# Layer 2 of an expert network: expert results written in tile order and gathered back by token, on one Trainium2 core

## The edit

In layer 2 SP writes each `yo2` buffer to the next 128 rows of `expert_out` with a plain DMA, in tile order. The route keeps, for each token, the two positions of its results in that order (`posu`) and no longer makes `idxs`. In `C2` GpSimd issues two gathers per token tile, 44 in all, each of 128 rows of 1 KB, in place of SP's 22 plain loads. Layer 1 keeps its scatters.

```diff
-        def take_two(v, s, i):
+        def take_two(v, s, i, landed="d", n=16):
             for t in (2 * i, 2 * i + 1):
-                v.wait_ge(s[f"d{t % 4}"], s.at(f"d{t % 4}") + 16 * (t // 4) + 16)
+                s.wait(v, f"{landed}{t % 4}", n * (t // 4) + n)
...
-            def sp(self, sp):
-                after(sp, self.experts, W[3])
-                expert_rows(sp, self.st)
+            def pool(self, pool):
+                s = self.st
+                after(pool, self.route, self.experts, W[3])
+                for t in range(KT):
+                    if t >= 4:
+                        s.wait(pool, "ta", (t - 4) // 2 + 1)
+                    for a in range(2):
+                        pool.indirect_dma_start(yg2[:, t % 4, a, :], None, ys_dram[0:TILES[E1] * P, :],
+                                                bass.IndirectOffsetOnAxis(ap=posu[:, a, t:t + 1], axis=0)).then_inc(s[GATHERED[t % 4]], 16)
...
-                        take_two(v, s, i)
+                        take_two(v, s, i, "g", 32)
...
                 numbers()
+                if self.kind == "top2":
+                    v.tensor_scalar(posu[:, 0:A, :], posf[:, 0:A, :], float(J * P - 1), None, ALU.min).then_inc(s["cw"], 1)
+                    return
                 link(v.scalar_tensor_tensor(c, a, 0.0, dump[:, 0:J], ALU.is_lt, ALU.mult))
                 v.tensor_tensor(idxs[:, 0:J], a, c, ALU.add).then_inc(s["cw"], 1)
...
+                s, n = self.st, LATER.ALL
                 if self.i != 1:
+                    for j in range(self.J):
+                        s.wait(sp, "yo", j + 1)
+                        sp.dma_start(ys_dram[j * P:(j + 1) * P, :], yo2[:, j % 4, :]).then_inc(s[f"w{j % 4}"], 16)
                     return
...
-                    for j in self.tiles(q):
+                    for j in self.tiles(q) if self.i == 1 else ():
                         s.wait(pool, "yo", j + 1)
                         pool.indirect_dma_start(ys_dram[:, :], bass.IndirectOffsetOnAxis(ap=idxs[:, j:j + 1], axis=0),
                                                 yo2[:, j % 4, :], None).then_inc(s[f"sc{j % 4}"], 16)
...
-                        s.wait(v, f"sc{j % 4}", 16 * (j // 4))
+                        s.wait(v, f"{self.written}{j % 4}", 16 * (j // 4))
...
-            c2.sp(sp)
+            e2.sp(sp)
...
             e2.pool(pool)
+            c2.pool(pool)
```

More of the change, by code:

```diff
@@ L1005, in build, with __init__ @@
             SPREAD = [(c, h) for c in range(2) for h in range(HEADS)]
-            def __init__(self, experts):
-                n = 16 * (KT // 4)
-                self.st = Stage("seq", d0=n + 16, d1=n + 16, d2=n, d3=n, ta=PR, ag=PR, le=PR, rs=PR, y=PR, t=PR, xh=PR, xl=PR,
+            def __init__(self, experts, route):
+                self.st = Stage("seq", **{g: 32 * len(range(u, KT, 4)) for u, g in enumerate(GATHERED[0:4])}, ta=PR, ag=PR, le=PR, rs=PR, y=PR, t=PR, xh=PR, xl=PR,
                                 tx=PR, xe=PR, pz=2, mm=PR, hh=PR, fm=len(self.SPREAD), nn=len(self.SPREAD))
-                self.experts = experts
+                self.experts, self.route = experts, route
                 self.done = [self.st.end(n) for n in ("xl", "xe", "pz", "mm", "hh", "nn")]
-            def sp(self, sp):
-                after(sp, self.experts, W[3])
-                expert_rows(sp, self.st)
+            def pool(self, pool):
[7 more added lines that the diff above has]
+                                                bass.IndirectOffsetOnAxis(ap=posu[:, a, t:t + 1], axis=0)).then_inc(s[GATHERED[t % 4]], 16)
             def pe(self, pe):
@@ L2486, in __init__ @@
                 self.st = Stage("seq", **{f"g{u}": 16 * sum(len(self.tiles(q)) for q in range(u, Q, 3)) for u in range(3)}, t3=Q, xf=Q, hm=2 * Q, ha=2 * Q, hi=2 * Q, lo=2 * Q,
-                                ym=J, yo=J, **{f"sc{u}": 16 * len(range(u, J, 4)) for u in range(4)},
+                                ym=J, yo=J, **{f"{'sc' if i == 1 else 'w'}{u}": 16 * len(range(u, J, 4)) for u in range(4)},
                                 **(dict(rh=LATER.ALL, rl=LATER.ALL, **{f"{n}{u}": 16 * len(range(u, LATER.ALL, 4)) for n in "dw" for u in range(4)})
@@ L2490, in __init__ @@
                 self.b1, self.func, self.route = b1, func, route
-                self.done = [self.st.end(f"sc{u}") for u in range(4)]
+                self.written = "sc" if i == 1 else "w"
+                self.done = [self.st.end(f"{self.written}{u}") for u in range(4)]
                 if i == 1:
@@ L2506, in sp @@
             def sp(self, sp):
+                s, n = self.st, LATER.ALL
                 if self.i != 1:
+                    for j in range(self.J):
+                        s.wait(sp, "yo", j + 1)
+                        sp.dma_start(ys_dram[j * P:(j + 1) * P, :], yo2[:, j % 4, :]).then_inc(s[f"w{j % 4}"], 16)
                     return
-                s, n = self.st, LATER.ALL
                 after(sp, self.route)
@@ L3716, in build @@
         e2 = Experts(2, _COLS["L2_b1"], ACT.Relu, r2)
-        c2 = C2(e2)
+        c2 = C2(e2, r2)
         gat = GAT("gat", [c2, W[3]])
```

## The program it belongs to

```python
def _L2_ffn_ref(x, Wg, bg, bias, W1, b1, W2, b2):
    x_flat = x.reshape(-1, 256)
    topk_vals, topk_idx = jax.lax.top_k(x_flat @ Wg + bg + bias, 2)
    topk_w = jax.nn.softmax(topk_vals, axis=-1)
    combine = (jax.nn.one_hot(topk_idx, 8, dtype=x.dtype) * topk_w[..., None]).sum(axis=1)
    h = jax.nn.relu(jnp.einsum('td,edh->teh', x_flat, W1) + b1)
    y = jnp.einsum('teh,ehd->ted', h, W2) + b2
    return jnp.einsum('ted,te->td', y, combine).reshape(x.shape)
# x = x + _L2_ffn_ref(layernorm(x), ...)
```

## Where the time went without the edit

| what | us |
|---|---|
| time, median of 3 runs (lowest to highest) | 2132.79 (2129.72 to 2132.9) |
| the profiled execution's own time | 2132.07 |
| its span in the profile | 2130.0 |
| PE busy | 1864.8 (88%) |
| DVE busy | 1517.3 (71%) |
| ACT busy | 1129.8 (53%) |
| POOL (GpSimd) busy | 454.2 (21%) |

### One profiled run, no edit

How to read it: one execution, slowest core, us unless ns; L and a number is a source line. 1 busy time by engine, 2 the same in 40 slices (tenths; PEclk the granted TensorE clock), 3 DMA queues, 4 the chain that set the end, 5 groups by cost and what they waited for, 6 DMA issues and landing times.

```text
span 2130.0 us, 41957 instructions
## 1 busy us (share of the span) xinstructions
PE 1864.8 (88%) x15580; PEld 1262.1 (59%) x15580; DVE 1517.3 (71%) x3193; ACT 1129.8 (53%) x2228; POOL 454.2 (21%) x531
## 2 busy tenths in 40 slices
PE   6999486999999999865995899949967999999998
PEld 3788343678888888764673588837754222222344
DVE  6877655667777758875666677555666788989786
ACT  7565366634434334534784556536656435455466
POOL 0000474201100103314672111127720000002010
PEclk9999688999999999986997999959988999999999
DMA  7999355668888979965677666162232333322100
GB/s 215 341 348 356 127 147 163 215 241 297 318 320 300 332 271 357 390 237 201 198 246 258 166 179 198 40 224 88 90 110 84 115 96 114 97 79 79 56 18 36
DMA packets 236570, 412.55 MB, mean 194 GB/s; under 512 B 20303, under 2 KB 188879, under 8 KB 217616
## 3 DMA queue, kind: packets, MB, share of 16 engines
q1 hardware_dynamic: 213108, 361.52, 50.0%
q0 software_dynamic: 13760, 39.68, 6.2%
q10 hardware_dynamic: 9504, 8.65, 1.2%
HBM read 316.02 MB, written 93.78 MB: 192 GB/s over the span
## 4 chain that ended last, share of the span: by engine, by line
PE 65%; DVE 18%; ACT 6%; issue 4%; DMA 4%; POOL 2%; SPq 0%; ACTq 0%; DVEq 0%; POOLq 0%
PE ps L2972 9%; PE ps L1129 9%; PE ps L1131 8%; PE ps L1130 8%; PE ps L2978 5%; PE ps L294 4%; PE ps L296 4%; PE ps L295 4%; PE ps L2604 3%; PE ps L2606 2%; DVE BIG L3172 2%; DVE BIG L1700 1%; DVE bst L518 1%; DMA BIG<-in_adj 1%; PE ps L2577 1%
## 5 line engine op out<-in xcount | busy, mean ns | idle before, releaser
L1129 PE MATMUL ps<-R,BIG 128*128 128x256 f16 (+1 forms) x1764 | 482.3, 273 | 3.0 <-ACT BIG L1595 2.4
L1131 PE MATMUL ps<-R,BIG 128*128 128x256 f16 (+1 forms) x1764 | 479.7, 272 | 0.0
L1130 PE MATMUL ps<-R,BIG 128*128 128x256 f16 x1764 | 479.3, 272 | 0.0
L2972 PE MATMUL ps<-BIG 128*64 128x452 f32 x1056 | 230.9, 558 | 22.3 <-DVE BIG L3172 20.0
L3172 DVE SCALAR_TENSOR_TENSOR BIG<-BIG 128x904 f32<-128x904 f32 x176 | 198.9, 1193 | 34.5 <-PE ps L2978 23.9
L1129 PEld LDWEIGHTS ps<-R,BIG 128*128 128x128 f16 x1764 | 170.5, 97 | 29.5 <-issue 3.0
L1130 PEld LDWEIGHTS ps<-R,BIG 128*128 128x128 f16 x1764 | 172.5, 98 | 20.4
L1131 PEld LDWEIGHTS ps<-R,BIG 128*128 128x128 f16 x1764 | 170.6, 97 | 23.2
L2972 PEld LDWEIGHTS ps<-BIG 128*64 128x64 f32 x1056 | 64.4, 136 | 181.2 <-issue 137.1
L3052 ACT ACTIVATE BIG<-X,BIG 128x64 f32<-128x64 f32 x264 | 70.2, 337 | 170.0 <-PE ps L2978 170.0
L294 PE MATMUL ps<-X,BIG 128*128 128x256 f16 (+1 forms) x568 | 138.8, 256 | 5.0 <-ACT X L2631 3.7
(11 more groups left out here) (475 smaller groups left out, 4392.7 us busy)
## 6 DMA issues: line engine op xcount, KB each, us to landing
BIG<-adj_split SPq DMA_DIRECT2D x63, 1376.0 KB, 6.3
BIG<-in_adjT SPq DMA_DIRECT2D x29, 1408.0 KB, 10.6
BIG<-in_adj SPq DMA_DIRECT2D x22, 1408.0 KB, 10.6
BIG<-in_adjT SPq DMA_DIRECT2D x66, 452.0 KB, 3.3
adj_split<-BIG SPq DMA_DIRECT2D x21, 1376.0 KB
XX<-in_f SPq DMA_DIRECT2D x70, 256.0 KB, 7.8
experts_split<-XX SPq DMA_DIRECT2D x64, 256.0 KB
BIG<-experts_split SPq DMA_DIRECT2D x16, 1024.0 KB, 13.3
```

Of the source, the lines that this page charges most:

```text
L1129: pe.matmul(out[:, 0:n], pr[:, 0, k, :], h[:, k, 0:n], start=start, stop=False)
L1130: pe.matmul(out[:, 0:D], pr[:, 0, k, :], l[:, k, 0:D], start=False, stop=False)
L1131: return pe.matmul(out[:, 0:n], pr[:, 1, k, :], h[:, k, 0:n], start=False, stop=stop)
L2972: pe.matmul(ps[rs, 2 * (h // 2) + c, 0:CW], self.G[:, u, h * HF:(h + 1) * HF], self.PT[:, u, h, cs], start=start, stop=stop)
```

## Forecast, written ahead of the run

It took C2 to become bound by GpSimd issuing gathers: 13 us slower pace plus 4.5 later first pair minus 4 backlog, about 0.5 off, about 13, taken as 14 for buffer waits; 2147 us, 8 in 10 between 2140 and 2156.

## Measured

The kernel now needs 0.74% more time.

The kernel got slower: 2148.77 us, median of 5 runs (2143.87 to 2150.94), against 2132.9 us before (median of 5 runs). The ratio is 1.0074, with a 95% interval of 1.0062 to 1.0086, so about 16 us.

A forecast was written before the change was run, and what follows sets the result against it.

The forecast's parts named there:

- freeing GpSimd in the expert stage gives nothing: Expert stage: TensorE is busy for all of 20 us, GpSimd 15.67 us without setting the pace, so no gain.
- a faster last write: End of the expert stage: a plain write replaces the last scatter, which took 2.40 us to land; under 1 us gained.
- the combination goes from VectorE's pace to GpSimd's: C2: four gathers per pair of tiles take GpSimd 5.10 us, against VectorE's 3.89 us per pair before.
- The price of a gather: C2: each gather costs GpSimd 1.28 us of issue time, as in layer 0, where 22 start back to back.
- The slower pace: C2: 1.21 us more per pair of tiles, about 13 us over eleven pairs.
- The later first pair: Start of C2: the first pair needs four gathers, against 2.94 us for the first load before; some 4.5 us more.
- The landing: Start of C2: the first pair's last gather lands about 3.9 us after it starts.
- The backlog given back at the end: End of C2: TensorE was working off a backlog, which a slower feed does not leave; 4 us given back.
- Extra waits for the four buffers: C2: a gather waits for the pair two before it, which may add some; about 13 us was taken as 14.

## Review

### Why the prediction was right, and which of its terms were off

The main cause of the slower time is GpSimd's issue time. In the combination of layer 2 it issues 44 gathers at 1.257 us each, four for each pair of token tiles, 5.03 us per pair, and VectorE, which had set the pace before, needs only 3.9 us for a pair. With the gathers alone, and the scatters kept, the kernel took 2150.9 us, as slow as the whole change (2148.77). With 22 gathers in place of 44, and the other half of the rows brought by plain loads, it took 2133.78 us, no different from before within its interval. With 88 gathers of half rows, the same bytes, it took 2202.34 us in its one run.

Point by point:

- That freeing GpSimd in the expert stage gives nothing, since TensorE was full there at full clock, was right. With ordered writes in the expert stage and plain loads in the combination, the ratio was 0.9999 (0.9987 to 1.0011), and TensorE stayed busy for all of the 20 us from 1500 to 1520 us while GpSimd's busy time fell from 15.67 to 6.82 us. Under 1 us was put down for a faster last write: in that trace it landed after 1.69 us, where the last scatter had taken 2.40. A gain of this size does not show in the kernel's time.
- That the combination goes from VectorE's pace to GpSimd's was right in its mechanism. The price of a gather was read from layer 0's gathers, 1.28 us each; here it is 1.257 us.
- The slower pace was put at 13 us and came to 14.7 us; this term was mis-sized, by two errors of opposite sign. It took 3.89 us as VectorE's pace for all pairs before, which is the pace of the middle. The first pairs went faster, every 2.8 to 3.4 us, because the pipeline's later work had not begun: VectorE's 0.68 us operation on an earlier pair's products first comes behind the fourth pair's sum, at 1588.74 us. The mean over the ten steps from the first pair to the last was 3.67 us before and 5.15 us after, so a step cost 1.47 us more and not 1.21. Against that, eleven steps were counted where there are ten. The mean after is above GpSimd's 5.03 us because of the last step, 6.15 us: the last gather, of the tile with only 20 tokens, landed 3.94 us after its start, while VectorE used the first pair's last gather 2.79 us after its start. Why it landed later was not tested.
- The later first pair was put at 4.5 us (its own figures, 3.8 + 3.9 - 2.94, give 4.8). It came to 4.0 us with the gathers alone, and to 3.1 us in the whole change, where the faster last write lies in the same stretch. The landing was taken from the median of layer 0's gathers, 3.9 us, and was too long: here the first pair's last gather was used after 2.79 us, and in the kernel with 22 gathers the median landing is 2.9 us.
- The backlog given back at the end was put at 4 us, without a row for its size, and came to 3.0 us: the time from the last pair's sum to the last product taken out fell from 14.30 to 11.33 us.
- Extra waits for the four buffers were allowed for, in the rounding up to 14. There were none: every one of the 43 gaps between gathers is GpSimd's own 0.30 us.

The errors of the sizes go both ways and partly cancel, which is luck: 3.1 + 14.7 - 3.0 = 14.8 us in the two profiles, where the forecast had 4.5 + 13 - 4 - 0.5 = 13 and one more us for buffer waits that did not occur. The measured change of 16 us lies 2 us above the 14 that were forecast. What the combination does not account for, some 1 us, is not placed, since single executions differ by more than that: over the six profiled ones the last expert result came between 1567.1 and 1573.6 us, and the time behind the last product taken out was 499.6 to 502.7 us, shortest with 88 gathers.

The Trainium skill, "Perfetto Trace Analysis", says in its section "DMA Instruction — SWDGE (GPSIMD)" that the profiled end of such an instruction is when the descriptors have been generated, not when the data has moved. The trace agrees: the last gather's instruction takes 0.95 us, and the data is waited for until 3.94 us after its start. The Trainium skill, "Perfetto Trace Analysis", also names in its section "What "DMA-bound" means", as one case, an issuing engine whose track is solid DMA slices. The trace comes close to that case: GpSimd's DMA instructions of 0.95 us follow one another with 0.30 us between them, while between 1576 and 1634 us its queue's packets took 34.5% of the 16 DMA engines' time.

### What to carry to other kernels

Count indirect DMAs, not only their bytes. In this kernel, moving irregular access from the producer (50 scatters, hidden behind a stage in which TensorE is the limit) to the consumer (44 gathers, ahead of a short pipeline) moved GpSimd's issue time from a place where it cost nothing to one where all of it beyond the pipeline's own pace is waited for. With two gathers per pair of tiles, 2.5 us, that pace of 3.9 us still hid it. Before such a move, multiply the number of gathers in one step of the consumer's pipeline by the issue time of a gather that the trace already has, and compare it with that step's pace, read over all steps and not only in the middle.

### What was not expected

The issue time of a gather did not depend on the size of its rows here: 946 ns for 128 rows of 1 KB and 945 ns for 128 rows of 512 B, with 0.30 us before the next in both. Whether it depends on the number of rows was not tried.

In the two profiles some 1 us was also lost behind the stage. The slower feed looks like its cause, but the other runs speak against that. The first pass of layer 3's attention on VectorE started 16.64 us later than before, and its second 17.68 us later. The stretch between them, at the same work, before and then after (the stretch and its length in us, the busy time of PE, PEld, DVE, ACT and POOL, then TensorE's granted clock, the DMA share and GB/s; each pair of stretches lies 16.6 us apart):

```profile
1644.00:1648.00 4.00, 4.00 (x18) 0.93 (x16) 3.47 (x4) 0.24 (x1) 0.00 (x0) 0.64 0.40 118
1648.00:1652.00 4.00, 4.00 (x28) 1.07 (x28) 1.67 (x2) 1.26 (x5) 0.00 (x0) 1.00 0.02 4
```

```profile
1660.60:1664.60 4.00, 4.00 (x16) 0.73 (x12) 3.52 (x4) 0.28 (x1) 0.00 (x0) 0.50 0.42 116
1664.60:1668.60 4.00, 4.00 (x24) 1.07 (x22) 0.59 (x1) 0.59 (x3) 0.00 (x0) 0.86 0.02 4
```

TensorE's granted clock came up from the lower of its two levels (1.2 GHz) to the upper (2.4 GHz) later after the change: 0.50 and 0.86 of full speed where before it was 0.64 and 1.00. In both kernels TensorE had stood idle ahead of this work (from 1632 to 1640 us before, from 1648.6 to 1656.6 us after), while ScalarE and VectorE prepared the attention.

The time from the start of the first pass to that of the second was 11.51 us before and 12.55 us after. It was as long, 12.67 us, with 22 gathers, where the combination lost nothing, and short with the slow feeds: 11.79 us with the 44 gathers and the scatters kept, and 11.44 us with 88 gathers of half rows. So the later rise does not follow the feed. Each of these is one execution, and what decides it stays open.
